# Four residual layers on 32 images: group statistics in parts inside the loops, and the second layer's scaled sums in pieces on column tiles of 64

### What does this kernel compute?

```python
import jax.numpy as jnp
...
    def _L1_conv_ref(x, weight, w_scale, ps_scale_p, ps_scale_n):
...
        wq_p = lsq(jax.nn.relu(wg_t), s_w, 0, QP_W)
        wq_n = lsq(jax.nn.relu(-wg_t), s_w, 0, QP_W)
        xg_t = jnp.transpose(xg, (1, 0, 2, 3, 4))
        vconv = jax.vmap(conv2d, in_axes=(0, 0))
        psum_p = vconv(xg_t, wq_p)
        psum_n = vconv(xg_t, wq_n)
...
        out_p = jnp.sum(lsq(psum_p, s_p, QN_PS, QP_PS), axis=0)
        out_n = jnp.sum(lsq(psum_n, s_n, QN_PS, QP_PS), axis=0)
        return out_p - out_n
...
    x = x + _L0_conv_ref(_gn(x), L0_conv_fc1_w, L0_conv_fc2_w, L0_conv_fc2_b, L0_conv_weight)
    x = x + _L1_conv_ref(_gn(x), L1_conv_weight, L1_conv_w_scale, L1_conv_ps_scale_p, L1_conv_ps_scale_n)
    x = x + _L2_conv_ref(_gn(x))
    x = x + _L3_conv_ref(_gn(x), L3_conv_w_proj, L3_conv_b_proj, L3_conv_gn_w, L3_conv_gn_b, L3_conv_w_out, L3_conv_b_out)
    return x
```

### Which lines change?

- Group statistics are taken in parts (`STATS`) between the steps of the layers' loops, and without TensorE: VectorE swaps neighbouring channels with a shuffle. The first layer starts from the statistics of 4 pairs, and its other input statistics are taken in its loop.
- Normalisation and shifted copies of the second layer's first two pairs are started inside the first layer, and the projections of the first two pairs of the fourth layer inside the third, in other memory than before; GpSimd makes all splits.
- The second layer's sums use scales divided by their largest one, in two f16 parts instead of three bf16 parts; the result is multiplied back in the addition to x. The sum of the pair before is issued in five pieces after units 3 to 7 of the convolution. Convolution matmuls are halved in columns, 64 and 64.
- The first layer's output halves lie differently in the banks (3 additions per pair instead of 4). Hardware loops over pairs are unrolled, with constant waits, and the parameters are loaded in two DMAs.

```diff
--- before.py
+++ after.py
...
-        sps_part = part([128, 3, NG], BF16)
-        sdiag = part([128, 3, NG, C], BF16)
-        capped = part([128, T], BF16)
-        quant = [part([128, NG, T], BF16) for _ in range(4)]
...
+        sps_back = part([128, 1])
+        sps_part = part([128, 2, NG], F16)
+        sdiag = part([128, 2, NG, C], F16)
+        capped = part([128, T], F16)
+        quant = [part([128, NG, T], F16) for _ in range(4)]
...
+        STATS = {"0a": (0, 4), "0b": (4, 8), "0c": (8, 16), "1a": (0, 12), "1b": (12, 16), "2a": (0, 12), "2b": (12, 16),
+                 "3a": (0, 4), "4a": (0, 4), "3b": (4, 12), "4b": (4, 12), "3c": (12, 16), "4c": (12, 16)}
...
+        PRODUCTS = {10: "q", 11: "k", 12: "v", 14: "q", 15: "k"}
...
-                        wait_apart(sp, s_psum1, lin(lambda q: 8 * (q - 1) + 4 * im + 4, p, i, 2))
+                        sp.wait_ge(s_psum1, 8 * (p - 1) + 4 * im + 4)
                     for g in range(NG):
                         for k in range(2):
                             src = split1[p % 2][im * C + g * GC:im * C + (g + 1) * GC, k, :]
                             sp.dma_start(shifted[im][k * 3 * GC:(k + 1) * 3 * GC, g, 0:FLAT],
...
+                if p == 0:
+                    roots("0b")
+                if p == 4:
+                    roots("0c")
+                if p == 12:
+                    roots("1a")
+                if p == 14:
+                    act.wait_ge(s_w1q, 1)
+                    high(0)
...
-            def l1_conv(p, i):
-                for im in range(2):
-                    pe.wait_ge(s_shift[im], lin(lambda q: 32 * NG * (q + 1), p, i, 2))
-                    for g in range(NG):
-                        u = NG * im + g
-                        if 8 * p + u >= 2:
-                            pe.wait_ge(s_round, lin(lambda q: 8 * q + u - 1, p, i, 2))
-                        for c in range(2):
-                            for y in range(3):
-                                at = (y + c * HC) * WP
-                                rhs = shifted[im][:, g, at:at + HC * WP].rearrange(
-                                    "p (y x) -> p y x", x=WP)[:, :, 0:W]
-                                last = nc.tensor.matmul(ps[:, 2 * (u % 2) + c, 0:CH], w1[:, g, y, :], rhs,
-                                                        start=(y == 0), stop=(y == 2))
-                        last.then_inc(s_psum1, 1)
-            def l1_sum(p, i):
+            def l1_conv(p, u):
+                im, g = divmod(u, NG)
+                if g == 0:
+                    pe.wait_ge(s_shift[im], 32 * NG * (p + 1))
+                if 8 * p + u >= 2:
+                    pe.wait_ge(s_round, 8 * p + u - 1)
+                elif u == 1:
+                    pe.wait_ge(s_added, 3 * (NP - 1))
+                for c in range(2):
+                    for y in range(3):
+                        top = (y + c * HC) * WP
+                        rhs = shifted[im][:, g, top:top + HC * WP].rearrange("p (y x) -> p y x", x=WP)[:, :, 0:W]
+                        for at in (0, C):
+                            last = nc.tensor.matmul(ps[at:at + C, 2 * (u % 2) + c, 0:CH], w1[:, g, y, at:at + C],
+                                                    rhs, start=(y == 0), stop=(y == 2), tile_position=(0, at))
+                last.then_inc(s_psum1, 1)
+            def l1_sum(p, first, end):
                 bank = 4 + 2 * (p % 2)
-                pe.wait_ge(s_quant, lin(lambda q: 8 * (q + 1), p, i, 2))
-                if p >= 2:
-                    pe.wait_ge(s_sumx, lin(lambda q: q - 1, p, i, 2))
-                for c in range(2):
-                    for n in range(3 * NG):
-                        g, k = n // 3, n % 3
-                        for im in range(2):
-                            last = nc.tensor.matmul(
-                                ps[im * C:(im + 1) * C, bank + c, 0:CH], sdiag[:, k, g, :],
-                                quant[2 * (p % 2) + im][:, g, c * CH:(c + 1) * CH],
-                                start=(n == 0), stop=(n == 3 * NG - 1))
-                last.then_inc(s_sum, 1)
...
-            group_stats(2)
-            def step2(k, q, p, i):
-                def at(n, m=1):
-                    return lin(lambda r: m * (r + q - p) + n, p, i, 2)
+                if first == 0:
+                    pe.wait_ge(s_quant, 8 * (p + 1))
+                    if p >= 2:
+                        pe.wait_ge(s_sumx, p - 1)
+                    elif p == 0:
+                        pe.wait_ge(s_added, 3 * NP)
+                for k in range(first, end):
+                    c, n = divmod(k, 2 * NG)
+                    g, half = divmod(n, 2)
+                    for im in range(2):
+                        last = nc.tensor.matmul(
+                            ps[im * C:(im + 1) * C, bank + c, 0:CH], sdiag[:, half, g, :],
+                            quant[2 * (p % 2) + im][:, g, c * CH:(c + 1) * CH],
+                            start=(n == 0), stop=(n == 2 * NG - 1), tile_position=(0, im * C))
+                if end == SUM_STEPS:
+                    last.then_inc(s_sum, 1)
+            SUM_STEPS = 4 * NG
+            SUM_AT = {3: (0, 3), 4: (3, 6), 5: (6, 9), 6: (9, 12), 7: (12, SUM_STEPS)}
+            def l1(p):
+                for u in range(2 * NG):
+                    l1_conv(p, u)
+                    if p >= 1 and u in SUM_AT:
+                        l1_sum(p - 1, *SUM_AT[u])
+            for p in range(NP):
...
+            def product(p):
+                n = n_product(p)
+                pe.wait_ge(s_e2[0], 2 * (p + 1))
+                pe.wait_ge(s_taken, n)
+                pe.wait_ge(s_xs, 1 if n < 3 else 2)
+                if PRODUCTS[p] == "v":
+                    v_product(0)
+                else:
+                    qk_product("w" + PRODUCTS[p], 0)
...
+            for p in range(NP + 3):
+                l2(p)
+                if p == 0:
+                    l1_sum(NP - 1, 0, SUM_STEPS)
...
+            def group_front(name, source, gm):
+                span = STATS[name]
+                n = slice(*span)
+                link(v.stream_shuffle(flat(swapped, span), flat(source, span), [k ^ 1 for k in range(32)]))
+                v.tensor_tensor(flat(both, span), flat(source, span), flat(swapped, span), ALU.add)
+                link(v.tensor_tensor(dev[:, n], source[:, n, 0], swapped[:, n, 0], ALU.subtract))
+                v.tensor_scalar(gm[:, n], both[:, n, 0], 0.5, None, ALU.mult)
+                link(v.scalar_tensor_tensor(tmp[:, n], dev[:, n], 0.25, dev[:, n], ALU.mult, ALU.mult))
+                link(v.scalar_tensor_tensor(tot[:, n], both[:, n, 1], 0.5, tmp[:, n], ALU.mult, ALU.add))
+                v.tensor_scalar(tot[:, n], tot[:, n], EPS, None, ALU.add).then_inc(s_var, 1)
+            def group_back(name, gr):
...
-            for k in range(3):
+            link(v.tensor_scalar(sps_abs[:, :], P("l1_sps_all"), -1.0, None, ALU.mult))
+            link(v.tensor_tensor(sps_abs[:, :], sps_abs[:, :], P("l1_sps_all"), ALU.max))
+            link(v.tensor_reduce(sps_top[:, :], sps_abs[:, :], AX.X, ALU.max))
+            v.tensor_scalar(sps_back[:, :], sps_top[:, :], 1.0 / SPS_RANGE, None, ALU.mult)
+            link(v.reciprocal(sps_unit[:, :], sps_top[:, :]))
+            link(v.tensor_scalar(sps[:, :], sps[:, :], sps_unit[:, 0:1], SPS_RANGE, ALU.mult, ALU.mult))
+            for k in range(2):
                 link(v.tensor_copy(sps_part[:, k, :], sps[:, :]))
...
+            for p in range(4):
+                early_stats(p)
+            group_front("0a", mv, gmean)
+            dve.wait_ge(s_par, 16)
+            v.tensor_scalar(q_bias[:, :], P("bq"), DK**0.5, None, ALU.mult)
+            dve.wait_ge(s_bias, 1)
+            v.tensor_scalar(half_b_out[:, :], ps[:, 6, 0:1], P("b_out"), 0.5, ALU.add, ALU.mult).then_inc(s_init, 1)
+            group_back("0a", grstd)
+            pool_inputs(0)
+            hidden(0)
+            logits(0)
+            shares(0)
+            def mix(p):
...
+                    pool_inputs(1)
                 if p + 2 < NP:
-                    mix(p + 2, i)
-                dve.wait_ge(s_conv, lin(lambda q: q + 1, p, i, 2))
+                    mix(p + 2)
+                if 1 <= p <= 4:
+                    early_stats(6 + 2 * p)
+                    early_stats(7 + 2 * p)
+                if p == 4:
+                    group_front("0c", mv, gmean)
+                    group_back("0c", grstd)
+                    pool_inputs(2)
+                if p == 12:
+                    group_front("1a", mv, gmean)
+                if p == 13:
+                    group_back("1a", grstd)
+                    norm1(0)
+                if p == 14:
+                    norm1(1)
+                dve.wait_ge(s_conv, p + 1)
+                if p + 1 in FC1_PAIR:
+                    hidden(FC1_PAIR[p + 1])
+                if p + 1 in FC2_PAIR:
+                    logits(FC2_PAIR[p + 1])
```

(102 more changed lines are left out.)

820 lines of the change are left out of this document (396 added, 424 removed).

### What did one profiled run look like?

The page is one execution under the profiler, slowest core; times in us unless marked ns, Lnnn a source line. Parts: engine busy times, 40 slices in busy tenths (PEclk is TensorE's granted clock), DMA queues, the critical chain, the costliest instruction groups (busy, mean ns, idle before and its releaser), DMA issues.

```text
span 1621.3 us, 53478 instructions
## 1 busy us (share of the span) xinstructions
PE 1433.2 (88%) x22818; PEld 776.2 (48%) x22818; DVE 1250.0 (77%) x2555; ACT 1051.3 (65%) x1466; POOL 390.7 (24%) x266
## 2 busy tenths in 40 slices
PE   0699589999696589999999999999999999999996
PEld 0466345555596125544445544544445444454442
DVE  5688577888577488887888888888878888888862
ACT  0344266666363117787777777777777777787786
POOL 0500011110300402044152241440431513404111
PEclk9999799999797569999999999999999999999998
DMA  9000266665000441633724535436347255363432
GB/s 221 1 1 0 35 104 106 107 106 91 1 0 1 100 101 7 111 66 61 123 36 92 111 21 118 90 39 122 55 71 122 26 103 100 31 120 68 61 22 27
DMA packets 58858, 112.56 MB, mean 69 GB/s; under 512 B 20456, under 2 KB 44904, under 8 KB 58520
## 3 DMA queue, kind: packets, MB, share of 16 engines
q1 hardware_dynamic: 58296, 108.20, 40.2%
q0 software_dynamic: 352, 1.30, 0.3%
HBM read 54.29 MB, written 26.10 MB: 50 GB/s over the span
## 4 chain that ended last, share of the span: by engine, by line
PE 52%; DVE 15%; DMA 11%; ACT 7%; SPq 6%; issue 4%; POOL 4%; DVEq 0%; ACTq 0%; POOLq 0%
PE ps L1021 22%; PE ps L1098 10%; DVE arena L1445 8%; PE ps L933 5%; PE ps L908 4%; DMA arena<-arena 4%; PE ps L948 4%; DMA k_dram<-arena 2%; ACT arena L843 2%; ACT arena L722 2%; PE ps L995 2%; DMA q_dram<-arena 2%; DMA x<-x_in 2%; SPq L407 2%; SPq L438 2%
## 5 line engine op out<-in xcount | busy, mean ns | idle before, releaser
L1445 DVE TENSOR_REDUCE arena<-ps 128x1 f32<-128x392 f32 x1600 | 802.2, 555 | 161.8 <-PE ps L1021 161.5
L843 ACT ACTIVATE arena<-ps 112x784 f32<-112x784 f32 x896 | 699.1, 822 | 181.7 <-PE ps L1021 176.9
L1021 PE MATMUL ps<-arena 112*32 112x392 bf16 (+2 forms) x13312 | 705.2, 334 | 43.6 <-ACT arena L843 17.4
L1021 PEld LDWEIGHTS ps<-arena 112*32 112x32 bf16 (+2 forms) x13312 | 342.9, 95 | 463.6 <-DVE arena L1445 133.7
L1098 PE MATMUL ps<-arena 112*32 112x392 f32 x3584 | 375.9, 492 | 0.3 <-ACT arena L843 0.3
L622 POOL TENSOR_TENSOR arena<-arena 128x784 f32<-128x784 f32 x31 | 58.0, 1872 | 562.9 <-DMA arena<-arena 562.9
L933 PE MATMUL ps<-arena 96*128 96x392 f16 x768 | 142.2, 336 | 21.5 <-DMA arena<-arena 16.0
L722 ACT ACTIVATE arena<-ps,magic,arena 128x784 f32<-128x784 f32 x128 | 128.1, 1004 | 36.9 <-PE ps L933 36.6
L1098 PEld LDWEIGHTS ps<-arena 112*32 112x32 f32 x3584 | 110.8, 110 | 40.0 <-ACT arena L843 1.0
L933 PEld LDWEIGHTS ps<-arena 96*128 96x128 f16 x768 | 67.4, 98 | 94.9 <-ACT arena L722 29.7
L908 PE MATMUL ps<-arena 64*64 64x392 f32 x1152 | 102.2, 501 | 1.5 <-ACT arena L688 1.5
(11 more groups left out here) (132 smaller groups left out, 1178.9 us busy)
## 6 DMA issues: line engine op xcount, KB each, us to landing
arena<-arena SPq DMA_DIRECT2D x256, 84.2 KB, 2.7
arena<-q_dram SPq DMA_DIRECT2D x64, 294.0 KB, 4.9
arena<-k_dram SPq DMA_DIRECT2D x62, 294.0 KB, 4.6
q_dram<-arena SPq DMA_DIRECT2D x48, 196.0 KB, 6.8
k_dram<-arena SPq DMA_DIRECT2D x45, 196.0 KB, 4.0
x<-x_in SPq DMA_DIRECT2D x8, 784.0 KB, 21.1
out<-x SPq DMA_DIRECT2D x16, 392.0 KB, 5.2
arena<-arena SPq DMA_DIRECT2D x124, 49.0 KB, 6.2
```

What stands on the lines that cost most here:

```text
L843: nc.scalar.activation(probs[w % 2][:, 2 * pair:2 * pair + 2, :], two(2 * place, rows=slice(0, TT)), ACT.Exp).then_inc(s_taken, 1)
L1021: last = nc.tensor.matmul(to[at:end, :], stationary[:, at:end], moving, start=start, stop=stop, tile_position=(0, at))
L1445: nc.vector.tensor_reduce(mx[img % 2][:, c, v:v + 1], scores, AX.X, ALU.max).then_inc(s_mf, 1)
```

### How long did it take before?

| | before |
|---|---|
| time, median of 3 (range), us | 1622.87 (1622.33 to 1623.06) |
| profiled execution's own time / span, us | 1624.22 / 1621.3 |
| TensorE matmul busy, us (share) | 1433.2 (88%) |
| VectorE busy, us (share) | 1250.0 (77%) |
| ScalarE busy, us (share) | 1051.3 (65%) |
| GpSimd busy, us (share) | 390.7 (24%) |
| second layer's convolution matmuls (L933), busy us | 142.2 |
| second layer's sums (L948), busy us | 66.5 |

### Did it help?

Change in run time: -3.1%.

| | before | after |
|---|---|---|
| time, median (range), us | 1622.60 (1622.07 to 1623.06) | 1571.53 (1567.21 to 1575.98) |
| ratio, 95% interval | | 0.9686 (0.9658 to 0.9713) |
| span of the profiled execution, us | 1621.3 | 1565.4 |
| TensorE matmul busy, us | 1433.2 | 1413.5 |
| second layer's sums, busy us | 66.5 | 57.3 |

The account below looks back on a forecast made before the run. TensorE was taken to set the pace inside the layers and to idle at their borders. Savings of 25 + 21 + 12 + 37 + 2 = 97 us gave 1526 us, range 1500 to 1552.

Parts of the forecast that it names:

- these four terms: Start and three layer borders: TensorE's idle time there goes, 25, 21, 12 and 37 us less.
- 7 us for the projections that moved: Third to fourth layer: projections move into the third layer at full clock, cost 7 us there, leaving 37 net.
- work moved into a loop costs nothing there: Layer loops: statistics and first shifted copies move inside; only the projections were charged, 7 us.
- the size of a pair of the second layer: Second layer: a pair stays near 13.3 us against 13.5 before, 2 us less in all.
- the refill of the shifted copies would end last: Second layer: 8 issues of 592 ns plus a landing need about 8 us, no longer covered by the whole sum.
- this layer's term: Second layer: 22 us less TensorE work, but only 2 us less time expected, as the refill ends last.
- The third of the sums that was saved: Second layer: two parts of three cut the sums from 66.5 to 44 us, with little of that expected as gain.
- the half clock at the borders: First to second layer: granted clock 0.58; with the slow clock behind the border, 21 us go.
- two column tiles of 64 run side by side: Second layer: sums' 329 ns matmuls show tiles already overlap, so halving the convolution's columns costs little.
- its strongest rival: Second layer: without overlap, the convolution's 142 us of TensorE would double, near 1668 us; chance of slower 0.03.

### Why was the prediction wrong: the borders gave what was forecast, the loops that took their work in did not hold it for free?

**The main cause of the gain.** The kernel is 51 us faster, and the two traces, of single executions, differ by 56 us. The start and the three borders between layers gave 106 us: 29.8 up to the first convolution, then 18.9, 13.9 and 43.4 us. The layers took back 50 us of them. TensorE had 1.2 us of matmuls in each of the first two borders and 15.5 in the third. That step was right: the forecast gave these four terms 25, 21, 12 and 37 us, the last after 7 us for the projections that moved, so 102 us in all before those 7. This is the balance of two traces; no run undoes a border by itself. The second layer's own part had no share in the gain: put alone into the kernel before, it made it 4 us slower (ratio 1.0024, 1.0007 to 1.0041).

The forecast was 97 us. Of the 41 us between that and the traces' 56, the first layer took 13.7, the second 13 (11 more, where 2 less were forecast), the third 10.7 beyond the 7 for the projections, and the fourth layer 7.6; the borders gave 4 more than forecast.

**First step that failed: work moved into a loop costs nothing there.** The sum had no term for VectorE. The first layer grew from 115.5 to 129.2 us. VectorE takes the statistics of 8 further pairs in steps 1 to 4 of the loop, works almost without a gap from 60 to 79 us, and TensorE stands 8.74 us at the small matrices of the third group; the matmuls behind run at half clock (5.71 us for 40 that take 3.52 otherwise). With the statistics of four pairs left out the gap was 3.79 us and the layer 4.3 us shorter.

The third layer grew from 89.0 to 106.7 us. The moved projections account for 7.8 us of that (four of 1.52 us, one of 1.73), against 7 forecast. Most of the rest is VectorE again: 4.62 us of TensorE's waiting at its start, 7.23 and 2.10 us in its tail, and the slow clock behind each. With the tail's statistics moved to the fourth layer, the 7.23 us became 0.67, and from the last sums to the maxima it took 99.4 us instead of 106.6.

**Second step that failed: the size of a pair of the second layer, forecast at 13.3 us.** The forecast said that with the sum spread among the units the refill of the shifted copies would end last, at about 8 us, and that a pair would stay near 13.3 us, 2 us less for the layer (16 such pairs would be 2.9 less). The mechanism held, the sizes did not. A pair took 14.23 us on average, and the layer 226.7 us instead of 215.7. In a pair at full clock the refill took 8.65 us (240.45 to 249.10 us) and the second image's four units with the pieces between them 5.51 us: 14.16 us. With half of the copies a full-clock pair took 12.86 us. The forecast counted eight issues of 592 ns and a landing. One issue in the refill took 1.84 us, while the profile shows a transfer of instructions. In the run with the second layer's part alone, with no such transfer and no issue over 0.61 us, a settled pair took 13.21 us, close to the forecast. What brings the transfers is not isolated; the loops over pairs are unrolled in the changed kernel and not in that run.

The other part of the miss is the clock, for which this layer's term had nothing. Five of 13 pairs had units at its lower level and took 14.57 to 16.18 us. In each of them the slow units stand right behind a wait of 1.9 to 2.0 us for ScalarE, which the prediction did not have. It comes from a second chain that the block of sums used to cover: VectorE clips the last units and normalises the next pair, ScalarE copies it and only then rounds the first unit of the pair. With the sum cut into pieces behind the fourth unit and later, TensorE has nothing to do in that time ahead of the third unit. While all copies are made, this wait lies inside the refill's time, and in a full-clock pair 1.11 us of waiting for copies still follow it; so it is the next limit and not the first, and with half the copies the slow units behind it took the gain: 1577.7 us, no less than the 1571.5 with all of them.

The order alone costs 26 us. With the same 16 steps in one block after the eighth unit the kernel took 1545.9 us and a pair near 12.3 us (12.5 on average): 8.0 us of refill and 4.3 us of units behind it instead of 5.5, the long wait for ScalarE gone, and no slow units in a settled pair. With the block and half the copies it took 1534.8 us, and a pair 11.6. The third of the sums that was saved should give about 1.3 us per pair (a block of sums takes 2.8 us instead of 4.2). With the block a pair is 0.6 us shorter than the 13.1 us of the kernel before; with half the copies as well, 1.5 us shorter. The pieces threw the saving away.

**The clock was counted once and came back elsewhere.** The forecast took the half clock at the borders as a cost that goes. There it went, and it turned up in the loops. In the layer's stretches the granted clock was 1.00 in the first layer and is 0.96 now, 0.98 and 0.95 in the second, 0.94 and 0.92 in the third. In the run with pieces and half the copies, pairs took 12.86 us at full clock and 14.54 us when the two units behind the 2.0 us wait ran mostly at 1.2 GHz. Why that run fell to the lower level in more pairs than the changed kernel (0.92 against 0.95) stays open.

**Right:** two column tiles of 64 run side by side. Four units of the convolution take 4.45 us as 48 matmuls of 64 columns and 4.44 us as 24 of 128. The doubling that the forecast named as its strongest rival, with a time near 1668 us, did not occur.

**Small and not pursued:** the first image's maxima took 3.6 us more and the rest of the fourth layer 4.0 us more. No run isolates them.

Some of the VectorE steps that were late were also slow. In the changed kernel's trace at the start of the third layer, while GpSimd fills memory (timeline):

```profile
388.52 8.47 POOL L574 MEMSET arena<- 32x3136 bf16 x3 [28.23 <-DVE x L1450]
...
391.57 2.77 DVE L1289 TENSOR_SCALAR arena<-x,gmean,grstd 128x784 f32<-128x784 f32 x1
...
394.40 1.65 PE L1038 MATMUL ps<-par,arena 128*112 128x128 f32 x7 [4.62 <-DVE arena L1289]
```

The same normalisation has a median of 688 ns in that trace and takes 2.77 us here, and TensorE waits 4.62 us for it. The Trainium skill, page "GPSIMD Engine Reference", section 1, says that GpSimd shares its SBUF interfaces with VectorE, and that they contend when VectorE is in a 2-port performance mode or has two inputs in SBUF. The trace agrees that VectorE is slower beside GpSimd, with 2.77 against 0.69 us; which of the two conditions held here, no run shows. No run takes GpSimd's work away either, so that its fills and splits cost VectorE this time is read from the overlap, not shown.

### What carries over to other kernels?

Before a block of work on the pacing engine is cut up or moved, ask which chains of the other engines it covers where it stands: list every wait that ends just behind it, not only the one that is known. Work taken from a border into a loop has a price on the engine that does it, in the steps where it lands; add up that engine's time step by step, and put nothing into the last steps of a pipeline, where each result is waited for. And when taking one wait away changes nothing in the time, look at single passes of the loop at full clock, and take two waits away together before dropping the idea.

### What did the runs show of the hardware?

- The granted clock fell again and again inside a loop in which TensorE was busy for 194.8 of 226.4 us. In the run with pieces and half the copies, two units took 3.86 us instead of 2.19 behind idle times of 2.02 and 2.03 us, though not behind all of them. In the run with the second layer's part alone the idle times were 0.90 and 1.26 us in the settled pairs, and no unit was slow behind them. The Trainium skill, page "TensorE: Matmul & The Clock Gate", Part 1, gives two states for this clock, a half rate of 1.2 GHz and a full rate of 2.4 GHz. The traces agree: at the lower level 12 matmuls of the convolution took 2.12 us and otherwise 1.16, and the 3.86 us are part slow and part fast.
- The time varies with it. The changed kernel's four executions took 1567.2, 1571.2, 1571.8 and 1576.0 us at mean granted clocks of 0.964, 0.961, 0.960 and 0.957, in that order, while those of the kernel before in the same comparison lay within 1 us. In a later comparison ten executions of the kernel before lay between 1617.2 and 1624.9 us, at 0.956 to 0.961.
- Small steps of VectorE on 8 to 16 columns take 0.17 us in the first layer. In the third layer's tail, where GpSimd was making its splits, three of them took 1.26 to 1.51 us; two took 0.70 and 0.79, and others beside them still 0.15 to 0.23.
- An issue of a shifted copy took 0.59 us by the median and up to 1.84 us. In the second layer of the changed kernel all 13 issues over 0.65 us overlap an instruction transfer of 16 KB; in seven pairs without such transfers, in the run with the second layer's part alone, the longest of 114 took 0.61 us.
